# Patch embedding: weights loaded ahead of the images, images in column halves, text rows on 112 partitions

**Profiler page.** The page is one execution under the profiler, slowest core; times in us unless marked ns, Lnnn a source line. Parts: engine busy times, 40 slices in busy tenths (PEclk is TensorE's granted clock), DMA queues, the critical chain, the costliest instruction groups (busy, mean ns, idle before and its releaser), DMA issues. The chain is left out here.

```text
span 3642.9 us, 81916 instructions
## 1 busy us (share of the span) xinstructions
PE 3052.2 (84%) x21332; PEld 2183.7 (60%) x21333; DVE 2068.9 (57%) x6927; ACT 1812.1 (50%) x5051; POOL 1314.3 (36%) x1838
## 2 busy tenths in 40 slices
PE   2999289898888988988888889888994149999998
PEld 2888155555555555555555555555552138888887
DVE  4675166566656665666566666665662654444443
ACT  0111166666666666666666666666672013333332
POOL 5667523333333333433333434333331102222222
PEclk9999699999999999999999999999996569999999
DMA  7794232222222322232223232323222204444342
GB/s 156 181 205 117 72 74 67 75 66 77 73 66 67 73 67 74 65 75 71 70 65 74 66 75 65 75 66 75 67 71 65 83 18 120 111 115 116 109 117 68
DMA packets 240269, 310.85 MB, mean 85 GB/s; under 512 B 29890, under 2 KB 194911, under 8 KB 237238
## 3 DMA queue, kind: packets, MB, share of 16 engines
q1 hardware_dynamic: 210582, 264.26, 29.2%
q0 software_dynamic: 25120, 40.46, 4.2%
q10 hardware_dynamic: 4224, 3.11, 0.4%
HBM read 224.94 MB, written 84.26 MB: 85 GB/s over the span
## 5 line engine op out<-in xcount | busy, mean ns | idle before, releaser
L868 DVE TENSOR_REDUCE neg_max<-psS 91x1 f32<-91x273 f32 x2304 | 875.8, 431 | 450.1 <-PE psS L573 274.5
L741 ACT ACTIVATE Pr<-psE 91x273 f32<-91x273 f32 x2304 | 787.0, 396 | 393.9 <-PE psE L583 300.9
L573 PE MATMUL psS<-Ks,Qs 96*91 96x273 bf16 x2304 | 563.9, 305 | 211.8 <-DVE neg_max L868 197.6
L583 PE MATMUL psE<-Qs,Ks 104*91 104x273 bf16 x2304 | 524.4, 299 | 12.0 <-ACT Pr L741 5.8
L573 PEld LDWEIGHTS psS<-Ks,Qs 96*91 96x91 bf16 x2304 | 272.1, 127 | 378.9 <-DVE neg_max L868 280.6
L1101 POOL DMA_INDIRECT routed_rows<-row,slot x192 | 188.0, 979 | 604.7 <-DVEq L975 545.4
L593 PE MATMUL psAttn<-Pr,V 128*32 128x273 f32 x4608 | 403.0, 423 | 0.0
L1080 POOL TENSOR_TENSOR qk_r<-qk_f,parts 96x273 f32<-96x273 f32 x256 | 174.8, 683 | 600.5 <-ACT qk_f L776 600.5
L1338 ACT ACTIVATE hidT<-psH,b_sb 128x256 f32<-128x256 f32 x456 | 174.4, 481 | 435.0 <-PE psH L1287 435.0
L1574 POOL DMA_INDIRECT out_rows<-res,dest x152 | 151.0, 993 | 644.1 <-DVE res L1534 612.3
L583 PEld LDWEIGHTS psE<-Qs,Ks 104*91 104x91 bf16 x2304 | 288.4, 127 | 87.9 <-ACT Pr L741 74.0
(11 more groups left out here) (214 smaller groups left out, 4907.7 us busy)
## 6 DMA issues: line engine op xcount, KB each, us to landing
qk_parts<-parts SPq DMA_DIRECT2D x256, 153.6 KB, 3.1
img<-in_x SPq DMA_DIRECT2D x28, 1344.0 KB, 19.1
w_now<-in_L_ffn_w SPq DMA_DIRECT2D x76, 384.0 KB, 3.6
Qs<-qk_parts SPq DMA_DIRECT2D x128, 153.6 KB
Qs<-qk_parts SPq DMA_DIRECT2D x192, 102.4 KB
Ks<-qk_parts SPq DMA_DIRECT2D x64, 307.1 KB
rowC<-routed_rows SPq DMA_DIRECT2D x76, 196.0 KB, 2.4
w_rest<-in_L_ffn_w SPq DMA_DIRECT2D x152, 96.0 KB, 3.4
```

Of the source, the lines that this page charges most:

```text
L573: nc.tensor.matmul(psS[u % 3][0:P, 0:NTOK], Qs[par][0:KH, hd, P * qt:P * qt + P], Ks[par][0:KH, hd, :], start=True, stop=True).then_inc(sc ...
L583: nc.tensor.matmul(psE[u % 2][0:P, 0:NTOK], Ks[par][0:SHIFTED, 4 * g + j, P * kt:P * kt + P], Qs[par][0:SHIFTED, 4 * g + j, :], start=True ...
L741: nc.scalar.activation(Pr[u % 12][0:P, :], psE[u % 2][0:P, 0:NTOK], ACT.Exp).then_inc(exped, 1)
L868: nc.vector.reduce_max(neg_max[par][:, qt, 4 * g + j:4 * g + j + 1], psS[u % 3][0:P, 0:NTOK], AX.X, negate=True).then_inc(maxed, 1)
```

**Starting point.**

| what | value |
|---|---|
| time, median of 3 runs | 3646.67 us (3639.51 to 3652.5) |
| the profiled execution: its time, its span | 3644.59 us, 3642.9 us |
| loads of the weights, all six issued | within 32.65 us from 1.76 us |
| stores of the first five tiles issued at | 106.80, 146.17, 189.25, 228.62, 269.18 us |
| last patch of the last tile staged from | 369.03 us |
| attention's first loads issued at | 405.09 us |
| one text piece (8 gathers, 2 adds, 1 store), late in the stage | starts 16.5 us apart (311.26 to 327.73 us) |

**Reference program.**

```python
# _L0_tok_ref: image, and four copies of it cropped at half a patch, side by side in the channels
offsets = [(0, 0), (HP, 0), (0, HP), (HP, HP)]
concat = jnp.concatenate([images] + [_crop_shift_pad(images, oh, ow) for oh, ow in offsets], axis=-1)
x = concat.reshape(Bn, g, P, g, P, C)
x = x.transpose(0, 1, 3, 2, 4, 5).reshape(Bn, g * g, P * P * C)
return x @ W + b
...
# _L0_txt_ref
tokens_embed = token_table[input_tensor]
segments_embed = segm_table[segment_label]
return segments_embed + pos[None, :, :] + tokens_embed
...
h = jnp.concatenate([h_image, h_text], axis=1)
h = h + attention(layernorm(h))
h = h + experts(layernorm(h))
```

**Patch.** The loads of the weights are divided between the queues of SyncE and ScalarE, three on each, and SyncE's stand ahead of its image loads. Images are loaded as a left and a right half of the columns, with a semaphore each, so that each contiguous piece in memory is 1344 bytes. VectorE waits for the left half ahead of a tile's first patch, and for the right one ahead of the eighth; a half is loaded anew when it has been ordered. VectorE sums the weights of one side at a time, each after its own three loads. The text is laid out on 112 partitions (16 samples x 7 runs of 11 places) x 44 columns, so that 88 gathers stand in place of 128 and 12 pieces in place of 16; the index lists are laid out on the host. GpSimd issues the gathers of the first two pieces, then waits for them and for VectorE's weight sums, and makes the sums of the border after that.

```diff
+TXI, TXQ = 16, 11
+TXP = TXI * TXT // TXQ
...
-        x_rows = x.rearrange("b (gy r) w c -> gy b (r w c)", gy=GRID)
+        x_rows = x.rearrange("b (gy r) w c -> gy b r (w c)", gy=GRID)
+        wrows = W.rearrange("(py s e g c) n -> s c py e g n", py=PATCH, s=2, g=GROUPS, c=CH)
...
-            def load(par, gys):
+            def load(par, gys, side):
+                n = ROW // 2
                 for i, gy in enumerate(gys):
-                    for q in range(2):
-                        n = PATCH * ROW // 2
-                        src = x_rows[bass.ds(gy, 1), :, q * n:(q + 1) * n].rearrange("o b n -> (o b) n")
-                        sp.dma_start(img[par][i * half:(i + 1) * half, q * n:(q + 1) * n], src)\
-                          .then_inc(img_loaded[par], 16)
+                    src = x_rows[bass.ds(gy, 1), :, :, side * n:(side + 1) * n].rearrange("o b r n -> (o b) r n")
+                    dst = img[par][i * half:(i + 1) * half, :].rearrange("p (r n) -> p r n", r=PATCH)
+                    sp.dma_start(dst[:, :, side * n:(side + 1) * n], src).then_inc((img_left, img_right)[side][par], 16)
...
-            load(0, (1, 2))
-            sp.wait_ge(w_loaded, 16 * KC)
-            load(1, (3, 4))
+            for k in range(CH):
+                sp.dma_start(wraw[:, k, :, :], wrows[0, k]).then_inc(w_loaded[0], 16)
+            for par in range(2):
+                for side in range(2):
+                    load(par, (2 * par + 1, 2 * par + 2), side)
             with sp.Fori(0, 2, 1) as pair:
                 k = 2 * pair
                 for par in range(2):
-
-                    sp.wait_ge(w_ready, 1)
-                    sp.wait_ge(ordered, (k + par) * tile_units + tile_units)
-                    load(par, (2 * k + 2 * par + 5, 2 * k + 2 * par + 6))
+                    for side in range(2):
+                        sp.wait_ge(w_ready, 1)
+                        sp.wait_ge(ordered, (k + par) * tile_units + GRID // 2 * (side + 1))
+                        load(par, (2 * k + 2 * par + 5, 2 * k + 2 * par + 6), side)
...
-            for k in range(KC):
-                act.dma_start(wraw[:, k, :, :], wrows[k // CH, k % CH]).then_inc(w_loaded, 16)
+            for k in range(CH):
+                act.dma_start(wraw[:, CH + k, :, :], wrows[1, k]).then_inc(w_loaded[1], 16)
...
-            dve.wait_ge(w_loaded, 16 * KC)
-
-            every, left, right = slice(0, KC), slice(0, 3), slice(3, KC)
-            for dst, groups, chunks in ((wv[0][0], (0, 1, 2, 3, 4), every), (wv[0][1], (0, 1, 2), left),
-                                        (wv[0][1], (0, 3, 4), right)):
-                src = [wraw[:, chunks, g, :] for g in groups]
...
+            for side, off in enumerate(((0, 1, 2), (0, 3, 4))):
+                chunks = slice(CH * side, CH * side + CH)
+                dve.wait_ge(w_loaded[side], 16 * CH)
+                for dst, groups in ((wv[0][0], (0, 1, 2, 3, 4)), (wv[0][1], off)):
+                    src = [wraw[:, chunks, g, :] for g in groups]
...
-                dve.wait_ge(img_loaded[par], loads)
+                dve.wait_ge(img_left[par], loads)
...
+                    if g + 2 == GRID // 2:
+                        dve.wait_ge(img_right[par], loads)
                     if g + 2 < GRID:
                         order(par, u0, g + 2)
...
+            pieces = [(b, q, min(q + TB, TXQ)) for b in range(BATCH // TXI) for q in range(0, TXQ, TB)]
...
+            def gather(n):
+
+                b, q0, q1 = pieces[n]
+                par = n % 2
+                for q in range(q0, q1):
+                    for table, rows, at in ((tok_table, tok_rows, idx_at[0]), (seg_table, seg_rows, idx_at[1])):
+                        pool.indirect_dma_start(rows[par][:, q - q0, :], None, table,
+                                                bass.IndirectOffsetOnAxis(ap=at[:, TXQ * b + q:TXQ * b + q + 1], axis=0))\
                             .then_inc(txt_got[par], 16)
...
+            def add(n, got):
+
+                b, q0, q1 = pieces[n]
+                par, many = n % 2, q1 - q0
+                pool.wait_ge(txt_got[par], got)
+                nc.gpsimd.tensor_tensor(seg_rows[par][:, 0:many, :], seg_rows[par][:, 0:many, :], pos_sb[:, q0:q1, :], ALU.add)\
                     .then_inc(with_pos, 1)
...
+                if n > 1:
+                    pool.wait_ge(txt_out[par], 16 * (n // 2))
+                nc.gpsimd.tensor_tensor(txt_sum[par][:, 0:many, :], seg_rows[par][:, 0:many, :], tok_rows[par][:, 0:many, :],
+                                        ALU.add).then_inc(summed, 1)
...
+            gather(0)
+            gather(1)
+
+            pool.wait_ge(txt_got[0], asked[0])
+            pool.wait_ge(txt_got[1], asked[1])
+            pool.wait_ge(w_ready, 1)
             (top, top_off), (bot, bot_off) = wv[1:]
...
             pool.sem_inc(border_ready, 1)
-            gather(0, 0)
-            gather(1, 1)
+            for n in range(len(pieces)):
+                add(n, asked[n % 2])
+                if n + 2 < len(pieces):
+                    gather(n + 2)
```

More of the change, by code:

```diff
@@ L86, in patch_embed @@
         psO = [ctx.enter_context(nc.psum_tensor(f"psO{i}", [128, 512], fp32)) for i in range(2)]
[L87 to L97, removed]
+        columns = BATCH // TXI * TXQ
+        idx_all = [sb(f"idx_all{i}", [TXP, columns], i32) for i in range(2)]
+        idx_f = [sb(f"idx_f{i}", [TXP, columns]) for i in range(2)]
+        wrap = [sb(f"idx_wrapped{i}", [TXP, columns]) for i in range(2)]
+        idx_at = [sb(f"idx_at{i}", [TXP, columns], i32) for i in range(2)]
+        tok_rows = [sb(f"tok_rows{i}", [TXP, TB, D]) for i in range(2)]
+        seg_rows = [sb(f"seg_rows{i}", [TXP, TB, D]) for i in range(2)]
+        txt_sum = [sb(f"txt_sum{i}", [TXP, TB, D]) for i in range(2)]
+        pos_sb = sb("pos_sb", [TXP, TXQ, D])
+        w_loaded, const_loaded, w_ready = [sem(f"w_loaded{i}") for i in range(2)], sem("const_loaded"), sem("w_ready")
+        img_left, img_right = ([sem(f"img_{side}{i}") for i in range(2)] for side in ("left", "right"))
         ordered, transposed = sem("ordered"), sem("transposed")
@@ L143, in _ @@
                     store(par, (2 * k + 2 * par + 1, 2 * k + 2 * par + 2))
-            sp.wait_ge(ordered, 5 * tile_units)
-            load(0, (0, GRID - 1))
+            for side in range(2):
+                sp.wait_ge(ordered, 4 * tile_units + GRID // 2 * (side + 1))
+                load(0, (0, GRID - 1), side)
             sp.wait_ge(staged, 5 * tile_units + 2)
@@ L159, in _ @@
                .then_inc(const_loaded, 16)
-            wrows = W.rearrange("(py s e g c) n -> s c py e g n", py=PATCH, s=2, g=GROUPS, c=CH)
-            for k in range(KC):
-                act.dma_start(wraw[:, k, :, :], wrows[k // CH, k % CH]).then_inc(w_loaded, 16)
+            for k in range(CH):
+                act.dma_start(wraw[:, CH + k, :, :], wrows[1, k]).then_inc(w_loaded[1], 16)
             act.sem_inc(copied_act, 2)
@@ L224, in _ @@
             dve.sem_inc(stored[1], 32)
-            dve.wait_ge(w_loaded, 16 * KC)
-            every, left, right = slice(0, KC), slice(0, 3), slice(3, KC)
-            for dst, groups, chunks in ((wv[0][0], (0, 1, 2, 3, 4), every), (wv[0][1], (0, 1, 2), left),
-                                        (wv[0][1], (0, 3, 4), right)):
-                src = [wraw[:, chunks, g, :] for g in groups]
[L231 to L234, removed]
+            for side, off in enumerate(((0, 1, 2), (0, 3, 4))):
[3 more added lines that the diff above has]
+                    src = [wraw[:, chunks, g, :] for g in groups]
+                    nc.vector.tensor_tensor(dst[:, chunks, :], src[0], src[1], ALU.add)
+                    for later in src[2:]:
+                        dve.drain()
+                        nc.vector.tensor_tensor(dst[:, chunks, :], dst[:, chunks, :], later, ALU.add)
             dve.drain().then_inc(w_ready, 1)
@@ L269, in _ @@
                 for par in range(2):
-                    tile(par, k * tile_units + par * tile_units, k * 16 + 32, k * 32 + 64)
-            tile(0, 6 * tile_units, 3 * 32 + 32, 4 * 64)
+                    tile(par, k * tile_units + par * tile_units, k * 16 + 32, k * 16 + 32)
+            tile(0, 6 * tile_units, 3 * 32 + 32, 4 * 32)
         @block.gpsimd
@@ L276, in _ @@
             pool.dma_start(idx_all[1][:, :], idx_seg).then_inc(txt_idx, 16)
-            pool.dma_start(pos_sb[:, :], pos).then_inc(txt_idx, 16)
+            pool.dma_start(pos_sb[:, :, :].rearrange("p q d -> p (q d)"),
+                           pos.rearrange("(o t q) d -> o t (q d)", o=1, q=TXQ).broadcast_to([TXI, TXT // TXQ, TXQ * D]))\
+                .then_inc(txt_idx, 16)
             pool.wait_ge(txt_idx, 48)
@@ L288, in _ @@
                 pool.drain()
[L290 to L301, removed]
-                            .then_inc(txt_got[par], 16)
@@ L304, in add @@
[L304 to L309, removed]
+            for i in range(2):
```

(38 more changed lines are left out.)

**Predicted.** Images, no longer the text, were to bound patch embedding: its end near 344 us, 61 us sooner, less about 9 us for transfers, leaves 52 us. Predicted 3595 us, range 3578 to 3615.

**Outcome.** The kernel now needs 0.51% less time.

The changed kernel took 3620.05 us (3604.13 to 3630.74) against 3638.97 us (3627.86 to 3652.50) for the kernel before on the same chips: a ratio of 0.9949, 95% interval 0.9931 to 0.9967. It is faster by about 19 us, where 52 were forecast. The profiled executions had spans of 3642.9 and 3624.1 us.

The account below looks back on a forecast made before the run.

Parts of the forecast that it names:

- The rest depends only on when that stage ends: Stages after patch embedding, which ended at 405.09 us: claimed to depend only on its end, so its gain carries through.
- The text sets the end before, and not after: Patch embedding: GpSimd's text set the end by 27.6 us; with 88 of 128 gathers, done near 290 us, ahead of images.
- The images start 33 us sooner: Patch embedding's image chain: weights land near 17 us, left half of first images near 32; staging's end goes 369 to 336.
- They hardly keep pace: Patch embedding's DMA transfers: some 60 MB at 210 GB/s take 286 us, last tile wants images near 272; about 9 us off.
- 1344-byte pieces at two thirds of the rate: Image loads, held unlikely: each of six tiles some 12 us longer, stage end near 416 us, kernel 3658; slower overall 0.02.

Follow-up runs that it names:

- eight kernels: The kernel before with 0, 9 or 128 empty instructions ahead of VectorE's work, and the changed kernel with 0, 18, 119, 120 or 128; ratios 0.9745 to 1.0211.
- the two kernels in which one more maximum ran before it: Empty instructions ahead of VectorE's work: 128 in the kernel before, ratio 0.9892; 119 in the changed kernel, ratio 0.9745.

**Why the prediction was wrong.**

The main cause of the measured outcome: the change makes patch embedding 52.7 us shorter, as forecast, and lengthens VectorE's program by nine instructions, which makes attention 36.1 us longer, although none of its lines changed. Nine empty instructions put into VectorE's work of the old kernel, which moved its code by eight, lengthened attention alike, from 2379.98 to 2412.07 us, and the kernel by 0.80% (interval 0.47 to 1.12%). With 120 empty instructions in the changed kernel, which put the waits in VectorE's code of attention back in their old place, the kernel took 3596.01 us, a ratio of 0.9857: the forecast had been 3595.

- **"The rest depends only on when that stage ends": the step that failed.** It took the stages after the changed one to be the same because their code is. They are the same instructions, but attention is a loop whose head VectorE reaches by a branch, and then it waits twice: until 3.1 to 3.5 us after the branch, and again until 8.1 to 8.6 us after it (medians in eight kernels). Which instruction the second wait catches follows from how long the program ahead is. Before, it caught the 28th after the branch, after the change the 19th, which is part of a chain that TensorE waits for (1.21 us in one round). That the place of VectorE's code sets attention's time is shown by the runs with empty instructions; the way from there to all of the 36 us is not.
- **How the 36 us are paid: in part open.** TensorE's 15,360 matmuls of attention took 2128.11 us instead of 2079.80 us of busy time, at a granted clock of 0.91 instead of 0.94, while its idle time fell by 12.2 us. By the trace's records of the clock it stood at the lower of its two levels, 1.2 instead of 2.4 GHz, for 453 us of attention instead of 305; with 119 empty instructions in the changed kernel, where attention took 2328.87 us, for 202 us. In the kernel before one sees a fall: from 1584 to 1587 us TensorE was busy for 0.27 us while VectorE was held, and from 1588.6 to 1595.4 us the clock was 0.50. The Trainium skill (TensorE: Matmul & The Clock Gate, section "HAM oscillation — how this bites in real kernels") describes waits for DMA between groups of matmuls after which the next group starts at the low clock; the trace agrees in the order, though the wait here was for VectorE, and TensorE was busy for 1.50 us at 1.00 before the clock fell.
- **Where the added time at the lower clock lies: not behind such waits.** In the changed kernel 22 of the 47 stretches at the lower clock, 182 of the 453 us, began where TensorE had not been idle for 1 us at a stretch in the 10 us before (one of 34, 26 of 305 us, in the kernel before): from 1655 to 1681.4 us it was busy for 24.10 us of 26.40 at a clock of 1.00, and then for 10.1 us without a pause at 0.50. Behind longer idle stretches the two kernels spent about as long at the lower clock, 271 and 279 us. Why the clock fell in those 22 places is not shown. Where both waits fall together (18 empty instructions), attention took 2501.29 us with TensorE's busy time as before, 2080.94 us: there the loss is idle time.
- **The text sets the end before, and not after: right.** GpSimd's last store of the text went out at 243.64 us; the forecast was near 290. The sum left out two gains: 16 gathers now go out from 21.93 us, ahead of the border's weight sums, and GpSimd waited for gathered rows for 2.3 us instead of 34.9. That cost the forecast nothing, since the images ended at 343.79 us.
- **The images start 33 us sooner: a term that was mis-sized, 27.4 us.** The weights' first half was in at 18.2 us and the second at 31.0 us, where both were forecast for 17. The last to come was the left half of the first images, at 37.7 us instead of 32; VectorE had its weight sums ready and waited 2.06 us for it. The sum counted 5.7 MB up to there. The DMA engines moved 213 GB/s over the first 37.8 us, some 8 MB: the table of positions alone was a load of 924 KB instead of 57.8 KB, and the first gathers ran beside it.
- **"They hardly keep pace", 9 us off for transfers: wrong, and close to the result by luck.** The DMA engines moved 208 to 260 GB/s from 80 to 225 us, 245 on average, more than the 210 that the sum took. No patch after the first waited for an image: the last tile's first half landed at 242.4 us, and VectorE took it up at 283.3 us. The 9 us made up for a first patch 5.9 us later than forecast and for 2.1 us more from the first patch to the last (305.93 against 303.78 us), so that 52 was forecast and 52.7 measured.
- **1344-byte pieces at two thirds of the rate: did not happen**, 223 GB/s from 20 to 40 us against 203 before.

**What to carry to other kernels.**

Before a gain or a loss is put down to a change, see whether the untouched stages kept their time; where they did not, look for idle time ended by "issue" (the engine waited for nothing that the profile shows) just behind a loop's branch, and repeat the measurement with some empty instructions ahead of the loop. Here the place of one engine's code was worth from -51 to +121 us in attention (2328.87 and 2501.29 against 2379.98), a range of 172 us, where the change itself was worth 53. These runs suggest that in a loop's first microseconds the instructions that other engines wait for are best placed ahead of the second wait: attention was shortest in the two kernels in which one more maximum ran before it.

**What the runs showed of the hardware.**

In this loop of 319 VectorE instructions a branch back costs VectorE two waits, and the second is tied to the code's place: moved by the change and by empty instructions, in eight kernels, from the 2nd to the 29th instruction after the branch, it ended 8.06 to 8.61 us after the branch (medians; single rounds 6.3 to 9.8 us). In every one of the eight kernels the step 128 instructions further on also takes 0.36 to 0.37 us longer than the same step in the kernels whose code stands elsewhere: behind the 155th instruction 0.62 against 0.25 us in the kernel before, behind the 146th 0.45 against 0.08 in the changed one, whose places are nine earlier (medians over the rounds). Another 128 on it shows in three kernels, among them the changed one (behind the 274th, 0.38 against 0.03 us), and not in the others.

The profile's DMA queues show what is fetched meanwhile (queue, kind: packets, MB, share), in the kernel before:

```profile
q14 instruction: 318, 2.61, 0.3%
```

2.61 MB in 318 packets is 8.2 kB a packet; in the trace's records all but seven packets of this queue have 8192 bytes. That fits 128 instructions of 64 bytes, the size that the Trainium skill gives for one (Vector Engine (DVE) Microarchitecture Reference, section "The three layers"), but no run shows that size directly. The waits go with these packets: in the eight kernels the last one to land ahead of the first wait's end landed 1.8 to 2.1 us after the branch, and VectorE went on 1.3 to 1.4 us behind it; the last one ahead of the second wait's end landed 6.5 to 7.0 us after the branch, and VectorE went on 1.6 us behind it (medians). In 193 of 232 rounds this last distance is within 0.25 us of its kernel's median, in rounds that were held long and in those held for a short time.

The Trainium skill (Runtime: NRT & Kernel Launch, section "Instruction fetch mechanics") says that a taken branch whose target isn't in the current window "forces a DMA fetch of the target page before execution can continue". The trace agrees with a first wait of 3.1 to 3.5 us. It also says that instructions are refilled in blocks of 256, and that crossing a boundary is mostly hidden; here the boundaries stand 128 apart, and behind a branch the next one was not hidden: it held VectorE for 1.65 us in one round of the changed kernel. Here the measurements decide.

That these waits are for code is argued from the places, the times and the packets; the records do not say for which engine a packet was.
